# Stores that wait for their own part, and delta-rule state copies moved from VectorE to ScalarE

## The diff under test

SyncE's two store steps of an attention (three key stores after all key parts, three query stores after all query parts) become six steps of one store each, in the order key high, query high, key middle, key rest, query middle, query rest; each waits for the semaphore of the part that it carries. VectorE's high and middle query parts get semaphores of their own for it. In the delta rule the copies of the 15 states and of the second half of TKV go from VectorE to ScalarE. The strings of ORDER are new for all five engines (those of PE, ACT and DVE are left out here).

```diff
--- before.py
+++ after.py
@@ -89,30 +89,30 @@
...
-    pool=("0231001122330011220303001100001112121122323222333333"),
-    sp=("00001111223223330000111122220313332300112323"))
...
+    pool=("3201001123230011220303000101001121121122322223333333"),
+    sp=("0000000011112111122223322233333300000000111121112221222023333331332302013312"))
@@ -125,16 +125,16 @@
 ACT_ONCE = """
     a_squared a_rstd a_k_squared a_q_squared a_rms_k a_rms a_k_high a_k_middle a_inverse f1_squared f1_rstd f1_axs
     f1_e1 b0_squared b1_rstd b0_rstd b_k_high b_k_middle b_max_rows b_inverse f2_squared f2_rstd
-    f2_axs f2_e1 d_squared d_rstd d_k_squared d_rk d_beta s_odd d_sigmoids s_inverse_odd s_tkv_first r_rows
+    f2_axs f2_e1 d_squared d_rstd d_k_squared d_rk d_beta s_odd d_sigmoids s_inverse_odd s_tkv_first s_tkv_kept r_rows
     r_squared r_rstd g1_n0_squared g1_n1_rstd g1_n0_rstd g1_down g1_kv_kept g1_exp g1_y g1_n2_squared
     g1_n2_rstd g1_e1 h_squared h_rstd h_pad h_first_tap h_gelu h_alpha h_sig_in h_beta
     g2_n0_squared g2_n1_rstd g2_n0_rstd g2_down g2_kv_kept g2_exp g2_y g2_n2_squared g2_n2_rstd g2_e1
     out_tok
 """
 DVE_ONCE = """
-    x0 a_xn a_k_turned a_kf a_q_parts a_rope_done a_vx a_y a_x f1_xn f1_e0 f1_spread f1_axw f1_x b_xn b_x1
-    b_vx b_kf b_q_parts b_max_parts b_y b_x f2_xn f2_e0 f2_spread f2_axw f2_x d_beta_weights d_xn g_ones d_norm2_guarded
-    d_k_kept s_even s_cleared s_diagonal s_beta_spread s_neg s_reads s_turned s_beta_rows d_v_kept s_inverse s_kv s_inverse_rows s_inverse_scaled s_inverse_even s_tkv_kept s_steps_kept s_q_rest r_on r_x g1_xn g1_x1 g1_q_kept g1_shifted g1_shares g1_x2 g1_xm g1_e0 g1_gate g1_x h_xn h_padding h_conv h_m h_x g2_xn g2_x1 g2_q_kept 
+    x0 a_xn a_k_turned a_kf a_q_high a_q_middle a_q_parts a_rope_done a_vx a_y a_x f1_xn f1_e0 f1_spread f1_axw f1_x b_xn b_x1
+    b_vx b_kf b_q_high b_q_middle b_q_parts b_max_parts b_y b_x f2_xn f2_e0 f2_spread f2_axw f2_x d_beta_weights d_xn g_ones d_norm2_guarded
+    d_k_kept s_even s_cleared s_diagonal s_beta_spread s_neg s_reads s_turned s_beta_rows d_v_kept s_inverse s_kv s_inverse_rows s_inverse_scaled s_inverse_even s_steps_kept s_q_rest r_on r_x g1_xn g1_x1 g1_q_kept g1_shifted g1_shares g1_x2 g1_xm g1_e0 g1_gate g1_x h_xn h_padding h_conv h_m h_x g2_xn g2_x1 g2_q_kept 
     g2_shifted g2_shares g2_x2 g2_xm g2_e0 g2_gate g2_x
 """
 POOL_ONCE = """
@@ -162,7 +162,7 @@
     act_gated=[("g1_gated", 2 * TT - len(GATED_ON_DVE)), ("g2_gated", 2 * TT - len(GATED_ON_DVE))],
     dve_gated=[("g1_scaled", len(GATED_ON_DVE)), ("g2_scaled", len(GATED_ON_DVE))],
     pe_chunk=[("s_chunk", CHUNKS - 2)],
-    dve_chunk=[("s_state", CHUNKS - 1)],
+    act_chunk=[("s_state", CHUNKS - 1)],
     loaded=[("tokens", 16)],
     stored_k=[("a_k_out", 16 * len(K_BANDS)), ("b_k_out", 16 * len(K_BANDS)), ("out_stored", 16)],
     stored_q=[("a_q_out", 16 * len(Q_BANDS)), ("b_q_out", 16 * len(Q_BANDS))],
@@ -389,9 +389,13 @@
 
 
             def dve_split_q(dve, L):
-                yield from link(dve, "dve", dve.tensor_copy(q_parts[:, 0, :], qf))
+                dve.tensor_copy(q_parts[:, 0, :], qf).then_inc(sem(L + "q_high"), 1)
+                yield
+                dve.wait_ge(*after(L + "q_high"))
                 yield from link(dve, "dve", dve.tensor_tensor(ta, qf, q_parts[:, 0, :], ALU.subtract))
-                yield from link(dve, "dve", dve.tensor_copy(q_parts[:, 1, :], ta))
+                dve.tensor_copy(q_parts[:, 1, :], ta).then_inc(sem(L + "q_middle"), 1)
+                yield
+                dve.wait_ge(*after(L + "q_middle"))
                 dve.tensor_tensor(q_parts[:, 2, :], ta, q_parts[:, 1, :], ALU.subtract).then_inc(sem(L + "q_parts"), 1)
 
             def act_split_k(act, at, L, n=P):
@@ -413,16 +417,32 @@
             def sp_spread(sp, at, L, kv=HEADS):
 
                 k_out, q_out = scratch["k_out" if kv == HEADS else "k_out_kv"], scratch["q_out"]
+                def store_k(band, part, n):
+                    sp.dma_start(k_out[band:band + n].rearrange("c p t -> p c t"), k_parts[0:kv * HD, part:part + n, :])\
+                        .then_inc(sem(L + "k_out"), 16)
+
+                def store_q(band, part, n):
+                    sp.dma_start(q_out[band:band + n].rearrange("c p t -> p c t"),
+                                 q_parts[:, part:part + 1, :].broadcast_to([P, n, SEQ])).then_inc(sem(L + "q_out"), 16)
+
+                yield at
+                sp.wait_ge(*after(L + "k_high"))
+                store_k(*K_BANDS[2])
+                yield at
+                sp.wait_ge(*after(L + "q_high"))
+                store_q(*Q_BANDS[0])
+                yield at
+                sp.wait_ge(*after(L + "k_middle"))
+                store_k(*K_BANDS[1])
                 yield at
                 sp.wait_ge(*after(L + "k_parts"))
-                for band, part, n in K_BANDS:
-                    sp.dma_start(k_out[band:band + n].rearrange("c p t -> p c t"), k_parts[0:kv * HD, part:part + n, :])\
-                        .then_inc(sem(L + "k_out"), 16)
+                store_k(*K_BANDS[0])
+                yield at
+                sp.wait_ge(*after(L + "q_middle"))
+                store_q(*Q_BANDS[1])
                 yield at
                 sp.wait_ge(*after(L + "q_parts"))
-                for band, part, n in Q_BANDS:
-                    sp.dma_start(q_out[band:band + n].rearrange("c p t -> p c t"),
-                                 q_parts[:, part:part + 1, :].broadcast_to([P, n, SEQ])).then_inc(sem(L + "q_out"), 16)
+                store_q(*Q_BANDS[2])
                 yield at + 2
                 sp.wait_ge(*after(L + "k_out"))
                 sp.dma_start(KX[0:SCORE_ROWS, 0:kv, :].rearrange("p h t -> p (h t)"), k_out.rearrange("c (d h) t -> (c d) (h t)", d=HD))\
@@ -996,24 +1016,13 @@
                     e.wait_ge(*after("s_inverse_scaled"))
                     e.tensor_scalar(T_t[:, :, 0, :], inverse_rows.rearrange(blocks, a=CHUNKS), odd_even[:, 0:1], None, ALU.mult)\
                         .then_inc(sem("s_inverse_even"), 1)
-                    yield 32
-                    e.wait_ge(*after("s_tkv_rest"))
-                    e.tensor_copy(TKV[:, CHUNKS // 2:, :], t_kv[:, CHUNKS // 2:, :]).then_inc(sem("s_tkv_kept"), 1)
                     yield 34
                     e.wait_ge(*after("s_steps"))
                     e.tensor_tensor(steps_t, turn_ident[:, :].unsqueeze(1).broadcast_to([P, CHUNKS, STRIP]), step_ps, ALU.subtract)\
                         .then_inc(sem("s_steps_kept"), 1)
-                    for c in range(1, CHUNKS):
-                        yield 35 + c
-                        if c == 1:
-                            e.wait_ge(*after("s_adds"))
-                        else:
-                            e.wait_ge(*after("s_chunk", c - 1))
-                        e.tensor_copy(states[:, c, :], state_ps[:, c - 1, :]).then_inc(sem("s_state"), 1)
-                        if c == 5:
-                            yield 40.5
-                            e.wait_ge(*after("s_less"))
-                            e.tensor_tensor(q_rest, KQ[:, :, 1, :], q_less, ALU.subtract).then_inc(sem("s_q_rest"), 1)
+                    yield 40.5
+                    e.wait_ge(*after("s_less"))
+                    e.tensor_tensor(q_rest, KQ[:, :, 1, :], q_less, ALU.subtract).then_inc(sem("s_q_rest"), 1)
                 if eng == "pe":
                     yield 1
                     e.wait_ge(*after("d_k_kept"))
@@ -1107,6 +1116,16 @@
                     yield 32
                     e.wait_ge(*after("s_tkv"))
                     e.activation(TKV[:, 0:CHUNKS // 2, :], t_kv[:, 0:CHUNKS // 2, :], ACT.Copy).then_inc(sem("s_tkv_first"), 1)
+                    yield 32.5
+                    e.wait_ge(*after("s_tkv_rest"))
+                    e.activation(TKV[:, CHUNKS // 2:, :], t_kv[:, CHUNKS // 2:, :], ACT.Copy).then_inc(sem("s_tkv_kept"), 1)
+                    for c in range(1, CHUNKS):
+                        yield 35 + c
+                        if c == 1:
+                            e.wait_ge(*after("s_adds"))
+                        else:
+                            e.wait_ge(*after("s_chunk", c - 1))
+                        e.activation(states[:, c, :], state_ps[:, c - 1, :], ACT.Copy).then_inc(sem("s_state"), 1)
 
             def r_layer(e, eng):
                 o_rows = tb
```

More of the change, by code:

```diff
@@ L91 @@
 ORDER = dict(
[L92 to L113, removed]
@@ L114 @@
-    pool=("0231001122330011220303001100001112121122323222333333"),
-    sp=("00001111223223330000111122220313332300112323"))
+    pe=("01010120202100312323112233332100000010101010302000121021021200101102300012102103221222023110121130111022"
+        "22012230231100213211121133303023132212123022101032332033102010132210003131323323122333333223233000303000"
+        "00303003003011033011131011010101220110210110000100220212000122002120212021230213001330111211330100123311"
```

(19 more changed lines are left out.)

## The program it belongs to

```python
x = x + attn_a(layernorm(x))      # 16 query heads of 8, 4 key/value heads, RMS norm, rope, tanh cap 50, causal
x = x + ffn(layernorm(x))         # low-rank experts, top 2 of 8
x = x + attn_b(layernorm(x))      # full attention with rope on half of a head
x = x + ffn(layernorm(x))
x = x + deltanet(layernorm(x))    # the delta rule, below
x = x + ffn2(layernorm(x))        # attention over the heads of a token, then 8 gated experts
x = x + hawk(layernorm(x))        # convolution over time and a gated linear recurrence
x = x + ffn2(layernorm(x))

def deltanet(x, Wq, Wk, Wv, Wb, ln_w, ln_b):    # 8 heads of 16
    ...
    def step(S, inp):
        qt, kt, vt, bt = inp
        Sk = einsum('bhk,bhkv->bhv', kt, S)
        S = S + einsum('bh,bhk,bhv->bhkv', bt, kt, vt - Sk)
        return S, einsum('bhk,bhkv->bhv', qt, S)
    _, o = scan(step, S0, (q, k, v, beta))
    return layernorm(o) * ln_w + ln_b
```

## The kernel as it stood

| | before |
|---|---|
| median of 3 executions | 535.17 us (534.59 to 539.87) |
| profiled execution: its time, its span | 532.81 us, 531.0 us |
| spans of the cores | 522.9 to 531.0 us |
| PE, DVE, ACT, POOL busy | 86%, 72%, 59%, 12% |
| mean granted TensorE clock of the profiled core | 0.925 |

### One profiled run, no edit

The page is one execution under the profiler, slowest core; times in us unless marked ns, Lnnn a source line. Parts: engine busy times, 40 slices in busy tenths (PEclk is TensorE's granted clock), DMA queues, the critical chain, the costliest instruction groups (busy, mean ns, idle before and its releaser), DMA issues.

```text
span 531.0 us, 15494 instructions; the slowest of 8 cores (522.9 to 531.0 us)
## 1 busy us (share of the span) xinstructions
PE 458.9 (86%) x6736; PEld 306.1 (58%) x6736; DVE 384.2 (72%) x906; ACT 315.3 (59%) x648; POOL 66.1 (12%) x60
## 2 busy tenths in 40 slices
PE   5946788977779989898979899989999998889897
PEld 3522345644434445466757677867677676758664
DVE  4992334679997765968566876577888678899972
ACT  3867999963147669573343113142579998972454
POOL 9220000012025645230000000000000000000000
PEclk9965999979879999999795887979999999999999
DMA  8574000045614000000000000000000000000001
GB/s 225 194 151 105 1 2 1 2 100 119 138 32 93 3 4 2 3 2 5 4 4 4 6 5 4 4 2 2 1 1 1 1 1 0 1 1 1 2 10 31
DMA packets 15233, 16.84 MB, mean 32 GB/s; under 512 B 1404, under 2 KB 13884, under 8 KB 14460
## 3 DMA queue, kind: packets, MB, share of 16 engines
q1 hardware_dynamic: 15164, 15.84, 12.3%
HBM read 10.10 MB, written 5.64 MB: 30 GB/s over the span
## 4 chain that ended last, share of the span: by engine, by line
PE 51%; DVE 23%; ACT 15%; DMA 4%; issue 4%; SPq 1%; POOL 0%; DVEq 0%; ACTq 0%
PE ps L920 8%; PE ps L487 5%; PE ps L1203 5%; PE ps L457 4%; PE ps L1223 4%; PE ps L1187 3%; DVE bands L1140 3%; PE ps L345 3%; PE ps L348 3%; ACT arena L503 2%; ACT L243 2%; PE ps L761 2%; DVE bands L1147 2%; DVE arena L808 2%; DMA bands<-q_out 2%
## 5 line engine op out<-in xcount | busy, mean ns | idle before, releaser
L457 PE MATMUL ps<-bands 128*128 128x256 bf16 (+1 forms) x256 | 47.4, 284 | 19.4 <-ACT arena L503 8.8
L512 ACT ACTIVATE arena<-ps,eps 128x512 f32<-128x512 f32 x64 | 41.9, 685 | 23.9 <-PE ps L457 23.7
L830 POOL TENSOR_TENSOR arena<-arena 128x512 f32<-128x512 f32 x32 | 40.9, 1297 | 63.6 <-PE ps L487 38.2
L808 DVE TENSOR_REDUCE arena<-ps 128x2 f32<-128x512 f32 x64 | 41.3, 685 | 7.9 <-PE ps L761 7.6
L457 PEld LDWEIGHTS ps<-bands 128*128 128x128 bf16 x256 | 17.6, 101 | 50.2 <-ACT arena L503 17.8
L644 DVE TENSOR_TENSOR arena<-arena,const_sb 128x1024 f32<-128x1024 f32 x16 | 19.2, 1222 | 29.7 <-ACT arena L510 29.6
L1140 DVE TENSOR_TENSOR bands<-arena,ps 128x2048 f32<-128x2048 f32 x16 | 35.9, 2282 | 1.4 <-ACT arena L1242 1.4
L1147 DVE TENSOR_TENSOR bands<-VX,arena 128x2048 f32<-128x2048 f32 x16 | 36.4, 2288 | 0.3
L348 PE MATMUL ps<-arena,const_sb 128*128 128x256 f32 x88 | 32.2, 459 | 4.8 <-ACT arena L368 3.5
L487 PE MATMUL ps<-arena,VX 128*32 128x256 f32 (+1 forms) x512 | 35.2, 374 | 0.8 <-DVE arena L644 0.8
L1203 PE MATMUL ps<-const_sb,bands 128*128 128x128 f32 x256 | 33.5, 281 | 2.2 <-DVE bands L1147 2.2
(11 more groups left out here) (278 smaller groups left out, 978.6 us busy)
## 6 DMA issues: line engine op xcount, KB each, us to landing
bands<-q_out SPq DMA_DIRECT2D x8, 384.0 KB, 5.5
w_sb<-weights_dram SPq DMA_DIRECT2D x1, 2284.0 KB, 15.2
q_out<-arena SPq DMA_DIRECT2D x8, 192.0 KB, 2.5
bands<-k_out SPq DMA_DIRECT2D x4, 384.0 KB, 6.0
q_out<-arena SPq DMA_DIRECT2D x8, 128.0 KB, 2.7
const_sb<-consts_dram SPq DMA_DIRECT2D x1, 768.0 KB, 7.9
k_out<-arena SPq DMA_DIRECT2D x4, 192.0 KB, 2.6
const_sb<-consts_dram SPq DMA_DIRECT2D x1, 592.0 KB, 7.2
```

Of the source, the lines that this page charges most:

```text
L457: ins = pe.matmul(ps[:, BANK, t * SEQ:(t + 1) * SEQ - lo], KX[:, hk, t * P:(t + 1) * P], QX[:, h, lo:SEQ], start=True, stop=True)
L512: act.activation(PR[:, n % RING, 0:width], scores, ACT.Exp, scale=scale, bias=ZERO)\
L808: e.tensor_reduce(neg_max[:, :, n], ps[:, BANK + n % 2, :].rearrange("p (t k) -> p t k", t=TT), AX_X, ALU.max, negate=True).then_inc(sem(" ...
L830: e.tensor_tensor(PS[:, s:s + 2, :], PR[:, n:n + 2, 0:SEQ], PR[:, n:n + 2, SEQ:2 * SEQ], ALU.add)\
```

## Forecast, written ahead of the run

It took query and key transfers to hold TensorE in the first attention and TensorE itself to limit the delta rule. 535.2 - 1.5 (stores) - 3.0 (copies) - 0.5 (order) = 530.2 us, 8 times in 10 between 523 and 537 us.

## Measured

Run time went up by 2.1%.

The changed kernel took 545.70 us (median of 4, 544.64 to 548.26) beside 534.88 us of the kernel before (median of 4, 533.89 to 539.87). The ratio is 1.0207, with a 95% interval of 1.0173 to 1.0241: slower by 2.1%, and outside the forecast range.

The account below looks back on a forecast made before the run.

Parts of the forecast that it names:

- the remade order: Whole kernel: the order of steps moves everywhere; the prediction gave it a gain of 0.5 us.
- 3 us for the copies: Delta rule: state copies leave VectorE, so TensorE's 3.6 us of copy waits and part of its other short waits shrink.
- 1.5 us for the stores: Both attentions together: split query stores leave earlier, about 1 us off a lane's head start; gain 1.5 us.
- The strongest way to the slow side: ScalarE holds exponentials or norms behind late state copies: 4 to 6 us lost, 541 us; slower by over 1% given 0.11.
- The durations: Delta rule copies: 0.191 us each on VectorE, estimated at some 0.2 us for 32 columns on ScalarE.
- the number of operations: Delta rule: 60 copies of 0.191 us plus four of 0.692 us leave VectorE, 14.3 us of 114.24 busy.
- the queue ahead of a copy on VectorE: Delta rule: queueing falls away; a 4.47 us pair of VectorE products can stand ahead of a state copy.
- the last lane's stores behind the third lane's load: First attention: the last lane's middle and last query stores, now also two key stores, stand behind a 384 KB load (5.98 us).
- the first query store as free two operations of VectorE earlier: Attention stores: the first query store can leave two DVE links earlier; only the last stays behind the final subtraction.

## Looking back

### Why the prediction was wrong

**The main cause: the order of steps.** The prediction gave the remade order a gain of 0.5 us. It costs 1.7% (1.0207 / 1.0035), about 9 us: with both code changes kept and the order of before put back the kernel took 537.62 us (ratio to before 1.0035, 1.0015 to 1.0056), with the new order 545.70 us (1.0207, 1.0173 to 1.0241). This is the step of the sum that failed: a term booked as a small gain with no row behind it was the largest part of the change, and a loss. The two gains that the sum took from the code changes, 3 us for the copies and 1.5 us for the stores, didn't come either.

**Where the order loses.** In the profiled executions the end of the last lane's second attention moved from 242.8 to 261.8 us, and the read-out of the first lane's delta rule from 276.7 to 298.9 us, though that lane's state copies began at 247.1 us before and at 250.9 us after. The chain of states needs one short group of matmuls after another, and the new order puts other work between them: from the first copy to the read-out TensorE ran 987 matmuls in 29.6 us before and 1392 in 48.0 us after. First before, then after:

```profile
247.10:276.70 29.60, 25.35 (x987) 20.37 (x986) 19.39 (x74) 11.05 (x25) 0.00 (x0) 0.88 0.02 5
```

```profile
250.90:298.90 48.00, 41.94 (x1392) 29.61 (x1396) 27.94 (x83) 18.35 (x56) 0.00 (x0) 0.78 0.02 4
```

The copies themselves, up to 276 and 277 us, are 15 on VectorE before and 8 on ScalarE after. ScalarE sat idle 8.2 us ahead of its 8 until TensorE had brought the state, VectorE 4.0 us ahead of its 15, so it was TensorE that kept the copies waiting:

```profile
L1012 DVE COPY arena<-ps x15: 149/186/193, 247.1 to 275.8; 128x32 f32<-128x32 f32 x15
```

```profile
L1128 ACT ACTIVATE arena<-ps x8: 173/192/198, 250.9 to 276.9; 128x32 f32<-128x32 f32 x8
```

All of the loss is there when the last delta rule ends (378.5 against 391.2 us). With the old order until 200 us and the new one behind, the kernel took 543.65 us (ratio to before 1.0161), with the two swapped 543.26 us (1.0141). So neither part can be put in alone without most of the loss, though each of these kernels also has a seam whose price is unknown. The late end of the last lane's second attention comes with the new order behind 200 us: it lies at 257.9 us in the first of the two and at 250.5 us in the second. Which of the displaced steps costs most was not separated; that the matmuls put into the first lane's chain cost the time is read from these rows, and no run moved them alone.

**The loss shows up as idle time and as clock.** In the profiled executions the mean core of the changed kernel has a span of 538.1 us, with the old order put back 534.3; TensorE was busy 460.2 and 458.4 us of it. So 1.8 of the 3.8 us are longer busy time and 2.0 are idle time. The time at the lower clock was nearly the same in these two, 81 and 79 us, so the order costs time without more of it too. TensorE's granted clock has two levels, 1.2 and 2.4 GHz; from 282 to 300 us of the changed kernel it was 0.50, the lower one, with this matmul of 256 columns in it, and before it was 1.00 at the same matmul:

```profile
282.00:300.00 18.00, 16.56 (x408) 11.55 (x408) 10.27 (x25) 6.96 (x23) 0.00 (x0) 0.50 0.02 4
...
L345 PE MATMUL ps<-x,const_sb x2: 634/715/796, 282.7 to 283.3; 128*128 128x256 f32 x2
```

```profile
261.00:268.00 7.00, 5.72 (x243) 4.13 (x236) 3.76 (x13) 2.56 (x6) 0.00 (x0) 1.00 0.02 5
...
L345 PE MATMUL ps<-x,const_sb x2: 379/431/483, 263.9 to 264.3; 128*128 128x256 f32 x2
```

It takes 0.715 us instead of 0.431. Ahead of the low stretch the changed kernel's TensorE idled 1.94 us until 276.3 us and 0.76 us until 280.2 us. The kernel before has low stretches too, as from 255 to 258 us, where its granted clock was 0.50 as well. Over the timed executions the cores of the changed kernel spent 83 us at the lower level, with the old order put back 71 us, and the kernel before 68 us (each worked out as twice one less the mean clock, times the mean span). Over the cores and executions of one kernel a microsecond more at the lower level goes with 0.16 (old order put back) to 0.31 us (changed kernel) more span, so the 12 us go with 2 to 4 us of the 5.2 us by which the mean core is longer. This is a correlation: no run changed the clock and nothing else. The Trainium skill, page "TensorE: Matmul & The Clock Gate", section Terms, puts the penalty at the throttled time multiplied by the missing share of the clock; that would be 6 us as an estimate for these 12. The cores show less, 2 to 4 us; that TensorE is not the limit at every moment here would explain it, but this is argued and not shown.

**The slowest core.** The metric is the slowest core, and it fell behind further: over the executions its span was on average 2.4 us over the mean of the cores with the old order put back (536.0 against 533.7 us) and 5.3 us with the new one (544.2 against 538.9). Of the 8.2 us between the two, 3 are spread between the cores. The kernel before had 3.5 us over the mean of its cores, and the changed kernel ran only four times, so the size of this part is rough.

**ScalarE as the danger: wrong too.** The strongest way to the slow side, as the prediction put it, was that ScalarE in the new order holds activations behind late state copies, 541 us. The slowdown came, but by another cause, and that 541 us is the nearest figure of the prediction is luck: with the copies back on VectorE and the new order kept, the kernel was slower still, 553.23 us (1.0323), and TensorE waited 8.6 us for copies instead of 3.3 us. Nor did the copies hold TensorE in the changed kernel: from 245 to 300 us it waited 0.7 us for one of them.

**The copies: no 3 us to be had.** The durations were right (0.197 us on ScalarE, 0.191 on VectorE) and so was the number of operations. But moving the copies alone, in the old order, made the kernel 0.4% slower (537.83 us; ratio 1.0011 to 1.0065). VectorE's busy time fell from 384.2 to 374.8 us, but TensorE's waits for copies went from 3.6 us in 11 to 4.5 us in 12. The prediction took the queue ahead of a copy on VectorE as something that would vanish. A copy on ScalarE stands in that engine's order too, among activations that mostly took 0.4 to 0.7 us; that this is what holds it is argued, not shown.

**The stores: no 1.5 us either.** Splitting the stores alone gave 537.26 us, ratio 1.0013 (0.9991 to 1.0034). The prediction saw what stands in the way, the last lane's stores behind the third lane's load, and still booked a gain. (It also counted the first query store as free two operations of VectorE earlier; the split has three behind the high part. No term hangs on it.) In the changed kernel the last lane's final pair of query stores was issued at 43.20 us, where the kernel before issued its three from 40.41 us; that lane's query load was issued at 47.09 us, before at 46.96 us, and TensorE's wait for these loads was 6.3 us instead of 7.1, well within the spread of the cores. With the split alone the wait was 8.2 us. So the first stores of a lane left earlier (the second lane's at 26.93 us, where its three had gone from 29.67 us) and the load behind the last lane's stores didn't.

### What to carry to other kernels

A static order of steps over several lanes is part of the program like any other: when it changes with the code, measure the code in the old order first, since here the code changes cost 0.35% and the order 1.7%. A term of a forecast that no row supports should stand as an uncertainty, not as a small gain. Relief of an engine that isn't the limit is worth only the waits that end on it, and these may move with the work to the next engine, as here from 3.6 us on VectorE to 4.5 us on ScalarE. For a transfer chain look at when its last link is issued, not the first.

### What the runs showed of the hardware

A PSUM to SBUF copy of 128x32 float32 costs ScalarE and VectorE almost the same, 0.197 and 0.191 us, while at 128x512 ScalarE took 0.594 us and VectorE 0.692 (medians, kernel before and after). The eight cores run the same program, yet in the changed kernel's profiled execution their spans lie between 531.7 us at a mean granted clock of 0.941 and 542.8 us at 0.918, and the core with the lowest clock isn't the slowest:

```profile
core 2: 531.7 us, clock 0.941
...
core 5: 541.1 us, clock 0.912
...
core 7: 542.8 us, clock 0.918
```
